# Turning a local unit's attention probabilities with one transpose and four ScalarE copies

### What is the reference?

```python
def attention(x, w_q, w_kv, w_out, b_out, sort_w):      # h = 16 heads, lh = 4 of them local
    ...
    blq = _bucketed(lq.reshape(B1, t, dh), buckets)
    blk = _look_around(_bucketed(lk.reshape(B1, t, dh), buckets), -1.0)
    blv = _look_around(_bucketed(lv.reshape(B1, t, dh), buckets), -1.0)
    ...
    dots = jnp.einsum('bnie,bnje->bnij', blq, blk)
    dots = jnp.where(bq_k[:, :, None, :] == -1.0, neg, dots)
    attn = jax.nn.softmax(dots, axis=-1)
    local_out = jnp.einsum('bnij,bnje->bnie', attn, blv).reshape(b, lh, t, dh)
    ...                                                  # the other 12 heads sort their buckets
```

### What was edited?

For local units, one VectorE transpose over all 128 partitions (it turns every 32 x 32 block in place) writes the 768 columns into the part of `p_diag` that local units do not use (blocks 24 to 29). ScalarE then copies the four groups of 32 partitions to the diagonal, in a new function `spread_probabilities`, called between its other reads. The scratch is freed by the transpose (`p_turned`). After a local pair that a sorted one follows, GpSimd clears blocks 24 to 29 again (`p_cleared`). Sorted pairs keep the four transposes. The new semaphores are left out here.

```diff
@@ -807,6 +809,14 @@
     def written_by(d):
 
         return 4 * 16 + 32 * (d + 1)
+
+    def local_units_before(i):
+
+        return sum(UNITS[True] for k in range(i) if is_local(k))
+
+    def p_turned_at(u):
+
+        return p_diag[:, u % 2, 24:30, :].rearrange("p a b -> p (a b)")
 
     def with_values(i):
 
@@ -952,6 +962,9 @@
             if i + 1 < N:
                 split_weights(i + 1)
             split_out_weights(i)
+            if is_local(i) and not is_local(i + 1):
+                pool.wait_ge(p_ready, units_before(i + 1))
+                pool.memset(p_diag[:, :, 24:30, :], 0.0).then_inc(p_cleared, 1)
             if i % 2 == 0 and i + 2 < N:
                 split_value_weights(i // 2 + 1)
 
@@ -1041,7 +1054,9 @@
             local = is_local(i)
             T, W, k = TILES[local], BLOCKS[local] * BK, units_before(i) + u
             act.wait_ge(s_done, k + 1)
-            if k >= 2:
+            if k >= 2 and (is_local(i) and u >= 2 or is_local(i - 1) and u < 2 and i):
+                act.wait_ge(p_turned, local_units_before(i) + u - 1)
+            elif k >= 2:
                 act.wait_ge(p_ready, k - 1)
             act.activation(scratch[:, u % 2, 0:2 * T * W].rearrange("p (r n) -> p r n", r=2),
                            quad[:, (u % 2) * 2:(u % 2) * 2 + 2, 0:T * W], ACT.Copy, scale=SCALE[local]).then_inc(s_read, 1)
@@ -1052,6 +1067,16 @@
             act.wait_ge(s_sub_done, units_before(i) + u + 1)
             sc = scratch[:, u % 2, 0:2 * T * W]
             act.activation(sc, sc, ACT.Exp).then_inc(s_exp_done, 1)
+
+        def spread_probabilities(i, u):
+            k = units_before(i) + u
+            act.wait_ge(p_turned, local_units_before(i) + u + 1)
+            if k >= 2:
+                act.wait_ge(pv_done, k - 1)
+            for j in range(BT):
+                rows = slice(j * BK, (j + 1) * BK)
+                ins = act.activation(p_diag[rows, u % 2, 0:24, rows], p_turned_at(u)[rows].rearrange("p (n q) -> p n q", q=BK), ACT.Copy)
+            ins.then_inc(p_ready, 1)
 
         def read_attended(i):
             U = UNITS[is_local(i)]
@@ -1075,13 +1100,17 @@
             if local:
                 exponent(i, 1)
                 read_projection(nxt, 0)
+                spread_probabilities(i, 0)
                 read_scores(i, 2)
+                spread_probabilities(i, 1)
                 read_scores(i, 3)
                 read_projection(nxt, 1)
                 exponent(i, 2)
                 exponent(i, 3)
+                spread_probabilities(i, 2)
                 if with_values(i):
                     read_values(nxt // 2)
+                spread_probabilities(i, 3)
                 read_attended(i)
                 if mixes(nxt):
                     read_sums(n)
@@ -1446,8 +1475,21 @@
             dve.wait_ge(s_inv_done, k + 1)
             dve.tensor_tensor(rows_of(i, u), rows_of(i, u), wide(i, u), ALU.mult).then_inc(s_norm_done, 1)
             dve.wait_ge(s_norm_done, k + 1)
+            if local:
+                if u >= 2:
+                    dve.wait_ge(p_ready, k - 1)
+                elif i % PAIRS:
+                    dve.wait_ge(p_ready, k - 1)
+                elif i:
+                    dve.wait_ge(pv_done, k - 1)
+                else:
+                    dve.wait_ge(pads_ready, 1)
+                dve.transpose(p_turned_at(u), scratch[:, u % 2, 0:2 * T * W]).then_inc(p_turned, 1)
+                return
             if k >= 2:
                 dve.wait_ge(pv_done, k - 1)
+            if is_local(i - 1):
+                dve.wait_ge(p_cleared, i // PAIRS + 1)
             for j in range(BT):
                 rows = slice(j * BK, (j + 1) * BK)
                 ins = dve.transpose(p_diag[rows, u % 2, 0:2 * T * BLOCKS[local], rows],
```

More of the change, by code:

```diff
@@ L767, in attention @@
     s_norm_done = sem("s_norm_done")
+    p_turned = sem("p_turned")
+    p_cleared = sem("p_cleared")
     p_ready = sem("p_ready")
```

### What does the profiler show before the change?

How to read it: one execution, slowest core, us unless ns; L and a number is a source line. 1 busy time by engine, 2 the same in 40 slices (tenths; PEclk the granted TensorE clock), 3 DMA queues, 4 the chain that set the end, 5 groups by cost and what they waited for, 6 DMA issues and landing times. The chain is left out here.

```text
span 2987.9 us, 54572 instructions
## 1 busy us (share of the span) xinstructions
PE 2750.4 (92%) x21122; PEld 2380.4 (80%) x21122; DVE 1925.1 (64%) x3116; ACT 1474.2 (49%) x2444; POOL 613.0 (21%) x524
## 2 busy tenths in 40 slices
PE   5899999999999999995789997889896999999997
PEld 4788888888888888874678776677786888899997
DVE  3577777777777777775755756855757443445452
ACT  1465566565556555554335544345453333454542
POOL 5011111111111111111100100100102153144543
PEclk7999999999999999996999997999996799999998
DMA  6200000000000000000422231323232121143432
GB/s 155 72 11 11 11 7 11 11 11 11 11 7 11 11 11 11 11 0 10 129 86 96 84 124 38 93 86 106 74 116 80 38 47 35 41 96 93 94 90 26
DMA packets 137935, 154.15 MB, mean 52 GB/s; under 512 B 10872, under 2 KB 113247, under 8 KB 134201
## 3 DMA queue, kind: packets, MB, share of 16 engines
q1 hardware_dynamic: 115232, 128.97, 14.2%
q0 software_dynamic: 16560, 16.89, 4.0%
q10 hardware_dynamic: 5992, 6.12, 0.7%
HBM read 99.52 MB, written 57.70 MB: 53 GB/s over the span
## 5 line engine op out<-in xcount | busy, mean ns | idle before, releaser
L309 ACT ACTIVATE t_h<-t_ps_h,t_b 128x512 f32<-128x512 f32 x384 | 265.9, 693 | 473.4 <-issue 391.7
L584 DVE TENSOR_TENSOR t_h_lo<-t_h,t_h_hi 128x512 fp32r<-128x512 f32 x384 | 265.5, 692 | 137.3 <-ACT t_h_hi L310 136.4
L423 PE MATMUL t_ps_h<-t_a_hi,t_w_hi 128*128 128x512 f32 x768 | 313.8, 409 | 12.7 <-ACT t_h_hi L310 10.9
L424 PE MATMUL t_ps_h<-t_a_hi,t_w_lo 128*128 128x512 f32 x768 | 301.2, 392 | 0.0
L436 PE MATMUL t_ps_y<-t_h_hi,t_w_hi 128*128 128x512 f32 x768 | 300.1, 391 | 0.0
L437 PE MATMUL t_ps_y<-t_h_hi,t_w_lo 128*128 128x512 f32 x768 | 299.3, 390 | 0.0
L310 ACT ACTIVATE t_h_hi<-t_ps_h,t_b 128x512 fp32r<-128x512 f32 x384 | 264.2, 688 | 0.0
L1917 PE MATMUL e_ps<-e_f_hi,e_w_hi 128*128 (+2 forms) x704 | 251.1, 357 | 0.0
L1919 PE MATMUL e_ps<-e_f_hi,e_w_lo 128*128 (+2 forms) x704 | 248.6, 353 | 0.0
L1918 PE MATMUL e_ps<-e_f_lo,e_w_hi 128*128 (+2 forms) x704 | 248.4, 353 | 0.0
L428 PE MATMUL t_ps_h<-t_a_lo,t_w_hi 128*128 128x512 f32 x768 | 237.3, 390 | 0.0
(11 more groups left out here) (269 smaller groups left out, 6694.4 us busy)
## 6 DMA issues: line engine op xcount, KB each, us to landing
e_w_stage<-in_we SPq DMA_DIRECT2D x64, 384.0 KB, 3.1
a_v_by_tile<-a_own_rows SPq DMA_DIRECT2D x40, 512.0 KB, 5.6
a_own_rows<-a_v_two SPq DMA_DIRECT2D x16, 1024.0 KB, 7.2
t_w_stage<-in_wf SPq DMA_DIRECT2D x56, 256.0 KB, 2.6
a_mixed_rows<-a_k_bk SPq DMA_DIRECT2D x12, 1024.0 KB, 4.8
a_v_by_tile<-a_mixed_rows SPq DMA_DIRECT2D x24, 512.0 KB, 7.8
rows_for<-t_fill ACTq DMA_DIRECT2D x5, 910.0 KB
e_xr<-rows_for SPq DMA_DIRECT2D x7, 650.0 KB
```

Of the source, the lines that this page charges most:

```text
L309: act.activation(h32[:, m % 2, :], ps_h[:, m % 2, :], ACT.Relu, bias=b1[:, l, m:m + 1])
L423: pe.matmul(ps_h[:, m % 2, :], w1(w_hi, par, kc, m), a_hi[:, b, kc, :], start=(kc == 0), stop=False)
L424: pe.matmul(ps_h[:, m % 2, :], w1(w_lo, par, kc, m), a_hi[:, b, kc, :], start=False, stop=False)
L584: dve.tensor_tensor(h_lo[:, m, :], h32[:, m % 2, :], h_hi[:, m, :].bitcast(F32), ALU.subtract).then_inc(h_lo_ready, 1)
```

### How long did it take before?

| what | us |
|---|---|
| time, median of 3 | 2990.53 (2990.35 to 2994.59) |
| the profiled execution's own time | 2989.66 |
| its span in the profile | 2987.9 |
| TensorE busy (PE) | 2750.4 (92%) |
| VectorE busy (DVE) | 1925.1 (64%) |
| ScalarE busy (ACT) | 1474.2 (49%) |
| all stream transposes into p_diag, line 1453, x160 | 180.7, mean 1130 ns |

### What was expected?

Each local pair was taken as one chain through VectorE, ScalarE and TensorE. Pairs 1 and 9 lose 4.2 us each, pair 8 loses 0.9, pair 0 gains 2: +7.3 us, 2997.8 us, between 2991.5 and 3004.0.

### Did it help?

The edit hardly moved the run time (+0.40%).

| kernel | us, median | lowest to highest | ratio to before, 95% interval |
|---|---|---|---|
| before | 2990.53 (9 runs) | 2983.23 to 2994.59 | |
| changed | 3000.88 (9 runs) | 2996.22 to 3009.66 | 1.0040 [1.0030, 1.0049] |

What follows compares the result with a forecast made beforehand.

Steps and rivals of the forecast that it cites:

- The main cause: Pairs 1, 8 and 9: ScalarE's copies precede the read of the third unit's scores, moving what follows by 3.3 us.
- The prices: Local units: one transpose over all partitions 0.98 us; four ScalarE copies about 3.3 us, from 0.81 us for 768 elements.
- the gain at the ends of pairs 0 and 8: Last unit ready 9.8 us after the exponential, not 12.2; pair 0 gains some 2 us, pair 8 loses only 0.9.
- The strongest way to no loss: Waits behind pairs 1 and 9 end on something else than the last products; their 8.4 us vanish, leaving about 2989.4 us.

### Why was the prediction right, and where its sizes were off?

The prediction was 2997.8 us between 2991.5 and 3004.0, slower with a chance of 0.60. Measured were 3000.88 us against 2990.53: inside the range, and slower by 10.35 us instead of 7.3.

**The main cause was as forecast.** Pairs 0, 1, 8 and 9 are the local ones, each with four units of work. The copies stand in ScalarE's queue ahead of the read of the third unit's scores, for which TensorE waits before the first unit's value products. Forecast was 3.3 us later in each of pairs 1, 8 and 9; TensorE's three waits grew from 6.6 to 16.0 us, 3.1 each. With only ScalarE's order altered, so that the first unit's copies and the read of the third unit's scores came after two of four projection reads, the waits fell to 8.9 us and the kernel to 2993.43 us. With the copies cut to one block of 24, it took 2986.32 us: the copies' length costs 14.6 us. Without GpSimd's clearing and its waits it took 3003.07 us, so that is no part of it.

**The prices were right.** The transpose of all partitions was put at 0.98 us and took 0.978; a copy at 0.81 us and took 0.84. The Trainium skill's page "VectorE: DVE Perf Modes", in "The three transpose paths", says that a transpose on VectorE is a grid of 32 x 32 blocks, each turned by itself. No row shows the blocks; what the trace adds is the time, 978 ns for 128 x 768 and 966 ns for 32 x 768, a quarter of the blocks. The Trainium skill's page "ScalarE: Activation LUTs", in "What ACT_TABLE_LOAD costs", gives 186 ns + 0.833 ns for each element of a partition, measured on tiles of 128 partitions with immediate scale and bias, by which 768 elements are an estimated 826 ns. The trace agrees: a copy of 128 partitions from PSUM took 0.81 us, and one of 32 partitions 0.84 us, so a quarter of the partitions saved nothing.

**The step that failed is the gain at the ends of pairs 0 and 8.** The prediction let the last unit's readiness (9.8 instead of 12.2 us after the exponential) decide there, some 2 us gained in pair 0 and 2.4 of 3.3 given back in pair 8. But before the change TensorE had waited only 0.33 and 1.53 us for the last unit, so an earlier last unit alone could give back no more than that:

```profile
1467.88 0.40 PE L1298 MATMUL a_quad<-a_p_diag,a_v_by_tile 128*64 128x128 f32 x2 [0.33 <-DVE a_p_diag L1453]
...
1914.43 0.40 PE L1298 MATMUL a_quad<-a_p_diag,a_v_by_tile 128*64 128x128 f32 x2 [1.53 <-DVE a_p_diag L1453]
```

And the third unit, which TensorE needs first, became ready later, not earlier: TensorE waited 5.3 us for it instead of 4.6, and in pair 8 its products then ran at a granted clock of 0.52 instead of 0.66; third and last unit took 8.40 us back to back. The last unit's copies were done at 1913.8 us of the span, and TensorE came to it at about 1916.4. Pair 0 gained 0.2 us and pair 8 lost 3.3. With the copies cut to one block, both units were ready earlier, and these two pairs were 3.6 and 3.2 us shorter than before: the full copies ate that gain.

**Not in the sum at all was TensorE's clock.** The first units' products behind the longer waits took 5.46, 5.10 and 5.63 us in pairs 1, 8 and 9, where they had taken 4.74, 4.75 and 3.08 before: 3.6 us together. In pair 9 it is 2.55 us, most of why that pair lost 7.6 us and not 4.2. That pair 1 lost 4.15 us, just as forecast, is in part luck: its last products ended 5.4 us later from the pair's start (3.0 by the wait, 0.7 by the slower products, 1.6 at the last unit's copies, which were forecast at 0.9), and 1.2 us came back behind them. The Trainium skill's page "TensorE: Matmul & The Clock Gate", in "What's actually happening", says that the array's clock is low by default and that activity releases it. The traces agree, with 0.54 and 0.53 in pairs 1 and 9 behind waits of 5.3 us, and 1.00 where products that nothing reads filled the wait. That fill did not make the whole kernel faster (3002.11 us with the change, 3003.15 us without it), since it made stretches longer that the change does not touch; the clock's share of the loss is therefore shown in the local pairs only.

**The strongest way to no loss did not happen.** It was that the work behind pairs 1 and 9 waits for something else than their last products, so that 8.4 us vanish. But the next pair did wait for them: its bucket sums began 1.5 us after the last products in both kernels.

**That the total came near the forecast is luck.** In the profiled execution the local pairs lost 14.8 us, twice the 7.3 of the forecast, and 4.0 us came back in the sorted pair behind pair 1, whose work is the same. Of these, 2.5 us are a shorter idle stretch of TensorE that no wait in the profile explains; the gain did not return in three variants of the changed kernel: with the other ScalarE order, with copies of one block, and without GpSimd's clearing.

### What carries over to other kernels?

Busy time moved from one engine to another is worth what each engine's queue holds at that place: 49.6 us less on VectorE were worth some 4 us at most, not clear of nothing, while 37.0 us of ScalarE's copying (1525.1 us busy with full copies, 1488.1 with copies of one block) cost 14.6. Before work is given to an in-order engine, look at what stands behind it in that queue and who waits for that; here two reads of 1.05 us, moved behind the first unit's copies in each local pair, gave back 7.45 us. Where a unit's earlier readiness is counted as a gain, look first at how long anyone waited for it. And price a longer wait of TensorE with the products behind it at the lower clock: here 3.6 us beside 9.4 us of waits.

### What did the runs show of the hardware?

- A ScalarE copy of 32 partitions x 768 took 0.840 us, as long as one of 128 partitions (0.81 us from PSUM); cut to 32 columns it took 0.226 us. Four copies of a quarter each cost four whole ones.
- The same 24 value products took 3.1 us at a granted clock of 1.00 and 5.1 to 5.8 us at 0.52 to 0.59, behind waits of TensorE of 5.3 us. Before the change, a wait of 2.0 us in pair 9 left the clock at 1.00, and one of 2.3 us in pair 1 was followed by 0.64.
- 208 TensorE instructions, put where TensorE waits in local pairs, made the kernel before 13.0 us slower (2990.12, measured beside it, to 3003.15). In its trace 7.0 us more were in six pairs whose work is the same, where the idle on the scores' line that no wait explains was 12.9 us instead of 7.0.
- All 69 idle stretches of TensorE of over 1 us that no wait explains, between 1415 and 2300 us of the seven kernels' traces, ended 1.2 to 1.8 us after a transfer on the instruction queue had landed. That TensorE waited for instructions there is likely, and untested.
